# Masked identity copy over the diagonal scores replaced by a one-element memset in a batch's first chunk

## The edit

Where `place` is 0, `wrap` no longer copies the identity into `s_bank`. It writes one element per partition of a new tile, `nothing`, and this memset increments `wrapped` as the copy did. Whatever earlier scores are in that half of DIAG stay there. For the other places nothing changes.

```diff
         ident = sb("ident", [P, P])
+        nothing = sb("nothing", [P, 1])
...
                 place = s.place(u // GROUPS)
                 wait_apart(dve, (s_ready, s.n(GROUPS, u + 1)))
-                far = s_bank[:, :, 0:P] if place else ident[:, :].unsqueeze(1).to_broadcast([P, 4, P])
-                dve.copy_predicated(s_bank[:, :, 2 * P + PREFIX:WIN], beyond[:, :].unsqueeze(1).to_broadcast([P, 4, P]),
-                                    far).then_inc(wrapped, 1)
+                if place:
+                    dve.copy_predicated(s_bank[:, :, 2 * P + PREFIX:WIN], beyond[:, :].unsqueeze(1).to_broadcast([P, 4, P]),
+                                        s_bank[:, :, 0:P]).then_inc(wrapped, 1)
+                else:
+
+                    dve.memset(nothing[:, :], 0.0).then_inc(wrapped, 1)
```

## The program it belongs to

```python
mg = jnp.arange(P)[None, None, :] <= q_pos[:, :, None]                # P = PREFIX = 16
diff = q_pos[:, :, None] - kt_pos[:, None, :]
mt = (diff >= 0) & (diff < W) & (kt_pos[:, None, :] >= P)             # W = WINDOW = 256
neg = jnp.asarray(-1000000000.0, sg.dtype)
scores = jnp.concatenate([jnp.where(mg[None, None], sg, neg), jnp.where(mt[None, None], st, neg)], axis=-1)
attn = jax.nn.softmax(scores, axis=-1)
...
x = x + ga * _L0_attn_ref(h, L0_attn_w_qkv, L0_attn_w_out)
h = _layernorm(x, axis=-1) * (1 + cb) + sb
x = x + gb * _L0_ffn_ref(h, ...)
```

## The kernel as it stood

| | |
|---|---|
| time, median of 3 runs | 3613.21 us (3613.2 to 3616.2) |
| profiled execution: time, span | 3616.04 us, 3614.3 us |
| granted TensorE clock, mean | 0.993 |
| TensorE busy | 3568.6 us (99%) |
| VectorE busy | 2383.0 us (66%) |
| ScalarE busy | 2362.4 us (65%) |
| GpSimd busy | 1581.4 us (44%) |
| chain that ended last | TensorE 94%, VectorE 2%, issue 2% |

### Its profile

One profiled execution on the slowest core, in us unless ns is written; L12 is line 12 of the kernel. 1 busy time (PEld: TensorE's weight loads), 2 busy tenths in 40 slices (PEclk: granted clock), 3 DMA queues, 4 the chain that ended last, 5 costly groups with the idle time before them and its releaser, 6 DMA issues.

```text
span 3614.3 us, 114899 instructions
## 1 busy us (share of the span) xinstructions
PE 3568.6 (99%) x44191; PEld 2313.2 (64%) x44191; DVE 2383.0 (66%) x7844; ACT 2362.4 (65%) x6846; POOL 1581.4 (44%) x4168
## 2 busy tenths in 40 slices
PE   8999999999999999999999999999999999999997
PEld 6666666666666666666666666666666666666664
DVE  4676666666666666666766766766766766666664
ACT  2667667666666666666666666666666676676664
POOL 3444444444444444444434444444444444444443
PEclk9999999999999999999999999999999999999998
DMA  4212122122222122122122122222122121221121
GB/s 170 66 58 74 58 70 74 58 64 72 66 65 72 56 66 80 56 66 70 50 82 70 51 73 65 65 73 65 58 79 66 57 74 58 70 74 59 64 72 33
DMA packets 222067, 245.59 MB, mean 68 GB/s; under 512 B 50945, under 2 KB 149249, under 8 KB 221522
## 3 DMA queue, kind: packets, MB, share of 16 engines
q1 hardware_dynamic: 221522, 238.22, 21.0%
HBM read 168.20 MB, written 35.82 MB: 56 GB/s over the span
## 4 chain that ended last, share of the span: by engine, by line
PE 94%; DVE 2%; issue 2%; POOL 1%; ACT 1%; SPq 0%; DMA 0%; POOLq 0%; DVEq 0%; ACTq 0%
PE d_bank L985 25%; PE pt_bank L1074 13%; PE d_bank L993 12%; PE d_bank L989 11%; PE s_bank L1017 10%; PE pv_bank L1099 10%; PE d_bank L996 3%; PE pv_bank L1102 3%; PE d_bank L1003 3%; PE d_bank L978 2%; PE d_bank L1000 1%; PE pt_bank L1081 1%; PE s_bank L953 1%; DVE s_bank L796 0%; DVE tmp L839 0%
## 5 line engine op out<-in xcount | busy, mean ns | idle before, releaser
L667 ACT ACTIVATE pts<-pt_bank 128x512 f32<-128x512 f32 (+1 forms) x1024 | 596.0, 582 | 1043.6 <-PE pt_bank L1074 1036.4
L985 PE MATMUL d_bank<-ht,wqkv 128*128 128x256 f32 x4160 | 1096.5, 385 | 1.3 <-ACT ht L577 1.3
L530 POOL TENSOR_SCALAR_AFFINE_SELECT pts<-pts 128x256 f32<-128x256 f32 x896 | 390.1, 435 | 1575.6 <-ACT pts L667 1575.6
L599 ACT ACTIVATE probs<-probs,negm 128x272 f32<-128x272 f32 (+1 forms) x2052 | 1038.4, 508 | 45.4 <-DVE negm L814 45.4
L985 PEld LDWEIGHTS d_bank<-ht,wqkv 128*128 128x128 f32 x4160 | 721.2, 191 | 240.3 <-issue 182.0
L796 DVE COPY_PREDICATED s_bank<-beyond,s_bank 128x512 f32<-128x512 int8 x448 | 310.9, 694 | 577.8 <-PE s_bank L1017 575.9
L814 DVE CUSTOM_DVE_ANT_0 probs<-s_bank,mask_none 128x272 f32<-128x272 f32 x1664 | 633.8, 437 | 14.3
L1074 PE MATMUL pt_bank<-ident,probs 128*128 128x128 f32 x3968 | 618.5, 277 | 10.0 <-ACT tails L625 10.0
L1074 PEld LDWEIGHTS pt_bank<-ident,probs 128*128 128x128 f32 x3968 | 468.3, 141 | 244.5 <-issue 181.8
L532 POOL TENSOR_SCALAR_AFFINE_SELECT pts<-pts 128x256 f32<-128x256 f32 x1024 | 453.5, 443 | 231.0 <-ACT pts L667 231.0
L993 PE MATMUL d_bank<-wo,ot 128*128 128x512 f32 x1040 | 518.1, 601 | 1.2 <-DVE tmp L839 1.2
(11 more groups left out here) (105 smaller groups left out, 3679.1 us busy)
## 6 DMA issues: line engine op xcount, KB each, us to landing
xin<-in_x SPq DMA_DIRECT2D x66, 512.0 KB, 5.1
x<-in_x SPq DMA_DIRECT2D x66, 512.0 KB, 4.0
out<-x SPq DMA_DIRECT2D x66, 512.0 KB, 2.9
xt<-in_x_t SPq DMA_DIRECT2D x64, 512.0 KB, 3.6
kw<-kw SPq DMA_DIRECT2D x64, 512.0 KB, 4.1
rts<-scr_r SPq DMA_DIRECT2D x1024, 32.0 KB, 1.9
scr_r<-rinvt SPq DMA_DIRECT2D x1024, 1.0 KB
spread<-scr_s SPq DMA_DIRECT2D x64, 256.0 KB, 3.2
```

Of the source, the lines that this page charges most:

```text
L530: pool.affine_select(out=pair[:, :, FAR, :], in_=pair[:, :, DIAG, :], compare_op=ALU.is_ge, fill=0.0, base=-1, pattern=[[0, 2], [-1, P]], ...
L599: act.activation(probs[:, h, lo:KEPT], probs[:, h, lo:KEPT], ACT.Exp, scale=-1.0, bias=negm[:, tile, h:h + 1], accum_out=sums[:, tile, h:h ...
L667: act.activation(pts[:, h:h + 2, lo:3, :], pt_bank[:, :].rearrange("p (a b n) -> p a b n", a=2, b=2)[:, :, lo - 1:2, :], ACT.Copy).then_in ...
L985: return pe.matmul(bk[:, gi * CH:(gi + 1) * CH], wqkv[:, k, col:col + P], ht[:, par, k, :], start=k == 0, stop=k == KD - 1)
```

## On the chip

Run time stayed within half a per cent, down by 0.3%.

The change took the kernel from 3613.20 us to 3602.71 us (medians of 9 runs each: 3612.03 to 3616.2 before, 3602.16 to 3605.42 after). The ratio is 0.997, with a 95% interval of 0.996 to 0.9981: 10.5 us, or 0.29%, less.

A forecast was written before the change was run, and what follows sets the result against it. TensorE, busy 99% of the span, was taken to bound the kernel. The batches' waits and the opening came off the time before: 3613.2 - 9.6 - 0.64 = 3603.0 us, range 3600.5 to 3608.5 us.

The forecast's parts named there:

- Worth only what lies on TensorE's path: Whole kernel: the 66 identity copies, about 0.70 us each, count only on TensorE's path, not as their 46 us sum.
- One copy a batch is slow, because of GpSimd's add: End of each batch's first chunk: copy takes 1.63 us behind GpSimd's add; removing TensorE's wait for tails saves 9.6 us.
- Will the memset be held as well?: Memset beside that add held until it ends: only 0.55 us a batch comes back, 3608.2 us; chance 20%.
- All the other copies run while TensorE has work.: Copies other than the delayed one per batch and the first at the start: they run while TensorE has work.
- The opening, 0.64 us: Very start: TensorE waits 1.9 us for the first maxima behind one undisturbed copy; the memset saves 0.64 us.
- The way to a slower end: Two other VectorE operations per batch fall under GpSimd adds, each losing 0.93 us, 14.9 us in all: 3617.9 us.

## Review

### Why the prediction was right in time, and which of its steps missed

**The cause.** In each of 8 batches TensorE waited 1.20 us for ScalarE's copy to `tails`, which came late because a VectorE copy of the identity took 1.63 us, in place of 0.70 us, beside a GpSimd add. The change takes this wait away, 9.6 of its 10.5 us. The plain work of the copies, some 0.70 us each, cost next to nothing. With every copy kept, but reading scores from PSUM in place of the identity from SBUF, the kernel took 3603.86 us, and 3603.32 us with only one copy a batch replaced; before it took 3613.41 us, and with the whole change 3602.71 us. With only the delayed copy put back into the kernel after it took 3609.87 us.

**Worth only what lies on TensorE's path.** Right. The prediction read TensorE at 99% busy and looked for its few waits and what fed them, and did not count the 46 us of VectorE's work. That forecast 3603.0 us, with 3600.5 to 3608.5 us as the range, and 3602.71 us was measured. That the two agree within 0.3 us is luck in part: the gain at the opening was put 0.4 us too high, and a short wait of 0.4 us, which also went, was left out of the sum.

**One copy a batch is slow, because of GpSimd's add.** Right. The copy took 1.63 us, ending 0.55 us after an add of 1.27 us that it had started 0.19 us behind. With scores as its source it took 0.67 us beside the same add. The Trainium skill has the rule, in SBUF — State Buffer, section Who interferes with whom: a VectorE instruction with two inputs in SBUF contends with a GpSimd instruction that reads SBUF. By that rule the copy with mask and identity in SBUF is held, and the one with only its mask there is not; both traces agree, 1.63 against 0.67 us. What was not separated is the pattern of the read: the identity was read repeatedly for four banks, the scores as they lie.

**Will the memset be held as well?** The prediction gave this 20% and 3608.2 us. It was not: 59 ns in all 66, also 0.23 us behind the start of that add. The small transpose that ran undelayed beside the same add had pointed the right way.

**"All the other copies run while TensorE has work."** This step missed, and the missing part did not show in the sum. Scores are worked in groups of four heads, eight groups to a chunk; the delayed copy is that of the first chunk's eighth group. The seventh group's copy starts 5 us ahead of it, and TensorE is busy beside it, but it held up one small GpSimd step of the reciprocal root for layer norm, 0.52 us in place of 0.20 us. Layer norm, the gated product and the eighth copy followed 0.3 us later each. With that one copy a batch replaced, the wait fell from 1.20 to 0.87 us; with all but the eighth replaced, it was 0.90 us. So the seventh copy adds 0.3 us to the wait as long as the eighth is slow, and the eighth is the one that makes it: with the eighth copy alone replaced and the seventh in place, these waits were gone altogether, as a memset there ends 1.57 us sooner, more than the whole 1.20 us. That is why the sum came out in spite of this step. The same step did cost something in what was expected of reading scores in place of the identity, which counted on the eighth copy alone: a copy 0.93 us shorter was to leave 0.27 us of each wait and 3605.8 us, but no such wait was left and 3603.86 us was measured, since the seventh copy no longer held up GpSimd either (its step took 0.19 us).

**The opening, 0.64 us.** This term was too large. The first copy, 0.70 us, is gone, but TensorE's wait for the first maxima fell only from 1.93 to 1.70 us. In the kernel before, the first row maximum follows the copy within 0.04 us:

```profile
66.64 0.70 DVE L796 COPY_PREDICATED s_bank<-beyond,ident 128x512 f32<-128x512 int8 x1 [8.66 <-PE s_bank L1017]
67.38 0.31 DVE L814 CUSTOM_DVE_ANT_0 probs<-s_bank,mask_tile 128x144 f32<-128x144 f32 x1
```

In the kernel after, it does not follow the memset at once:

```profile
62.62 0.06 DVE L801 MEMSET nothing<- 128x1 f32 x1 [7.79 <-PE s_bank L1021]
63.09 0.31 DVE L818 CUSTOM_DVE_ANT_0 probs<-s_bank,mask_tile 128x144 f32<-128x144 f32 x1 [0.42 <-DVE nothing L801]
```

VectorE stands idle for 0.42 us, which happens at this first one alone; at the second it is 0.03 us. No run looked at what takes this time, or whether it was hidden behind the copy before. Counted from the first scores, the first row maximum starts 1.40 us behind them before (67.38 - 65.98) and 1.17 us after (63.09 - 61.92): 0.23 us sooner, as the wait shows.

**The sum by the traces.** 8 x 1.20 us, a ninth, shorter wait for `tails` of 0.4 us, 0.23 us at the opening and a wait of 0.2 us for VectorE's `tmp`: 10.4 to 10.5 us, beside 10.5 us measured. The ninth wait, in an earlier group of the sixth batch's first chunk, is gone with the whole change and when all but the eighth group's copies are replaced. It stays when only the seventh or only the eighth is replaced, and also when all copies read scores, so it is not a copy held up over the identity; its cause stays open.

**The way to a slower end.** It had VectorE, 1.5 us earlier, meet GpSimd in two new places, for 3617.9 us. The trace of the kernel after has no wait of TensorE that was not there before.

### What to carry to other kernels

On an engine that is not the bottleneck, look for an instruction whose longest duration is far from its median, and read what the neighbouring engine was doing at that time: one such meeting in a batch cost far more than all the plain copies. A change of operand that costs nothing, PSUM for SBUF where any finite value will do, took away nearly as much as removing the work. Before calling an instruction harmless because the bottleneck is busy beside it, also look for what it slows down on other engines, and whether that chain ends in the wait.

### What the runs showed of the hardware

- The two engines hold each other up in both directions. VectorE's copy with mask and identity from SBUF took 1.63 us beside a GpSimd add, and 0.70 us by itself. GpSimd's 128x2 step took 0.52 us beside a copy with mask and identity from SBUF, which ended 0.05 us earlier than the step, and 0.19 us beside a copy of the same shape from PSUM.
- A third instruction that took longer is GpSimd's select on two transposed blocks, which ran beside the delayed copy in the kernel before: 0.86 us, and 0.41 us in the kernel after.

```profile
545.18 0.86 POOL L532 TENSOR_SCALAR_AFFINE_SELECT pts<-pts 128x256 f32<-128x256 f32 x1
```

```profile
540.78 0.41 POOL L533 TENSOR_SCALAR_AFFINE_SELECT pts<-pts 128x256 f32<-128x256 f32 x1
```

- The copies of the identity were not the only ones. A VectorE step of the same layer norm on 128x2 values, with a single tile as input, takes 1.22 us beside another GpSimd add, in the kernel after as before; its shortest is 0.17 us. What it costs was not tried.

```profile
532.13 1.28 POOL L540 TENSOR_TENSOR x<-tmp,x 128x512 f32<-128x512 f32 x1
532.22 1.22 DVE L726 TENSOR_SCALAR half_var<-var 128x2 f32<-128x2 f32 x1
```

- TensorE's granted clock moves the time of setup from execution to execution: 0.77 and 0.83 in the stretches that end at the first scores, with 4 us between these scores' starts, in kernels that are the same up to there. Behind the first scores it was 1.00 before and 0.68 after, between 66 and 70 us, which gives part of the 4 us back. Two profiles' spans are to be compared from a common event on, and one behind which the clock is the same in both.
